# A list schedule of attention computed with other lengths and weights, and a maxima lead of four units

## What was changed

The assumed lengths, several weights of the ranking and `DEEP` get other values. The cost of `values` now depends on the piece before it on TensorE: 0.23 us are added unless that piece was also `values`. Most pieces end 0.1 us later than their engine is free. `DEEP` also sizes the rotating buffers of the maxima (`part`, `neg`, `nd1`, `nd2`, `M3`). No instruction of the kernel is added or taken away by hand; which engine copies a stack may differ.

```diff
-DEEP = 5
+DEEP = 4
...
-LENGTH = {"rotate": 0.75, "take_v": 0.4, "cast_h": 1.28, "cast_m": 1.28, "sub1": 1.45, "sub2": 1.6, "stats": 2.2, "root": 1.5,
-          "norm": 1.1, "apply": 0.6, "rank": 2.0, "take": 0.62}
-COPIES = {"cast_h": 2.8, "cast_m": 1.5}
-TURNED = {"turn": (0.3, 0.68), "turn_out": (0.3, 0.69), "project": (1.75, 0.69), "turn_x": (0.3, 0.69), "logits": (0.3, 0.25),
-          "shift": (0.25, 0.4)}
+LENGTH = {"rotate": 0.73, "take_v": 0.35, "cast_h": 1.22, "cast_m": 1.22, "sub1": 1.41, "sub2": 1.6, "stats": 2.0, "root": 1.5,
+          "norm": 1.1, "apply": 0.55, "rank": 2.0, "take": 0.54}
+COPIES = {"cast_h": 3.5, "cast_m": 1.45}
+TURNED = {"turn": (0.44, 0.6), "turn_out": (0.44, 0.61), "project": (1.75, 0.62), "turn_x": (0.44, 0.61), "logits": (1.78, 0.2),
+          "shift": (0.25, 0.35)}
...
-    STACK_LEAD, URGENT = 30, 0.2
-    NEAR, AGE = 0.1, 0.1
-    SCORES, VALUES, STACKS, REST, SHIFT, TURN = 0.5, 3.0, 0.9, 3.0, -3.0, -2.0
-    order, banks, on_dve = [], {}, []
+    STACK_LEAD, URGENT = 30, 0.05
+    NEAR, AGE = 0.1, 0.05
+    SCORES, VALUES, STACKS, REST, SHIFT, TURN = 0.56, 4.82, 0.52, 1.98, -3.0, -1.4
+    order, banks, on_dve, on_pe = [], {}, [], [None]
...
-        kind = e[0]
+        kind, before = e[0], on_pe[-1]
+        if kind not in BEGINS:
+            on_pe.append(kind)
...
-            t = run("PE", at, 0.45) + PASSED
-            if max(t, free["DVE"]) + 0.62 <= max(t, free["ACT"]) + 1.0:
+            t = run("PE", at, 0.54) + PASSED
+            if max(t, free["DVE"]) + 0.61 <= max(t, free["ACT"]) + 0.96:
                 on_dve.append(e)
-                end[e] = run("DVE", t, 0.62)
+                end[e] = run("DVE", t, 0.61) + 0.1
             else:
-                end[e] = run("ACT", t, 1.0)
+                end[e] = run("ACT", t, 0.96) + 0.1
...
-            end[e] = run("DVE", t, 0.08 + 0.00104 * w if diag else 0.16 + 0.54 * len(pieces)) + 0.05
+            end[e] = run("DVE", t, 0.075 + 0.00105 * w if diag else 1.14) + 0.1
...
-            end[e] = run("ACT", run("PE", at, width(e[1]) * COLUMN + 0.005) + PASSED, 0.17 + width(e[1]) / 1200) + 0.05
+            end[e] = run("ACT", run("PE", at, width(e[1]) * COLUMN + 0.005) + PASSED, 0.11 + 0.00084 * width(e[1])) + 0.1
...
-            end[e] = run("PE", at, 0.14 + width(e[1]) * 4 * COLUMN) + 0.1
+            end[e] = run("PE", at, 0.23 * (before != "values") + width(e[1]) * 4 * COLUMN) + 0.2
         elif kind in TURNED:
             turn, copy = TURNED[kind]
-            end[e] = run("DVE", run("PE", at, turn) + PASSED, copy)
+            end[e] = run("DVE", run("PE", at, turn) + PASSED, copy) + 0.1
```

## The program it belongs to

```python
x = x + _L0_attn_ref(_layernorm(x), Wq, Wk, Wv, Wp)   # 16 query heads, 4 key/value heads, head size 16, RoPE, causal
x = x + _L0_ffn_ref(_layernorm(x), gate_w, w_gate_up, w_down, shared_gate_up, shared_down)   # 16 experts, top 2

scores = jnp.einsum('bkgtd,bksd->bkgts', Qg, K) * scale
scores = jnp.where(causal, scores, jnp.finfo(scores.dtype).min)
attn = jax.nn.softmax(scores, axis=-1)
out = jnp.einsum('bkgts,bksd->bkgtd', attn, V)
...
return out @ Wp.T
```

## Baseline

| | before |
|---|---|
| median time of 3 runs | 771.36 us (771.29 to 771.58) |
| the profiled execution's own time | 771.7 us |
| its span in the trace | 769.9 us |
| TensorE (PE) busy, of the span | 706.0 us, 92% |
| VectorE (DVE) busy | 540.0 us, 70% |
| ScalarE (ACT) busy | 423.7 us, 55% |
| GpSimd (POOL) busy | 179.3 us, 23% |
| DMA, mean over the span | 45 GB/s |

### Its profile

How to read it: one execution, slowest core, us unless ns; L and a number is a source line. 1 busy time by engine, 2 the same in 40 slices (tenths; PEclk the granted TensorE clock), 3 DMA queues, 4 the chain that set the end, 5 groups by cost and what they waited for, 6 DMA issues and landing times. The chain is left out here.

```text
span 769.9 us, 13136 instructions
## 1 busy us (share of the span) xinstructions
PE 706.0 (92%) x4221; PEld 349.3 (45%) x4222; DVE 540.0 (70%) x1305; ACT 423.7 (55%) x891; POOL 179.3 (23%) x285
## 2 busy tenths in 40 slices
PE   7766999999989999899999999998999999999992
PEld 5431433435343333323424323324467767777771
DVE  6799888988888888877788878813245744444428
ACT  5530667857767767377686676787732322222220
POOL 2533011110001010100101002112200157777730
PEclk9985899999999999999999999999999999999997
DMA  6000000000000000000000000000185022323328
GB/s 211 1 0 0 3 1 2 2 1 2 1 30 1 1 2 1 1 1 1 2 1 29 1 1 2 3 2 1 66 317 124 10 74 103 102 102 102 102 85 290
DMA packets 15002, 34.32 MB, mean 45 GB/s; under 512 B 2475, under 2 KB 9291, under 8 KB 14731
## 3 DMA queue, kind: packets, MB, share of 16 engines
q1 hardware_dynamic: 8323, 19.19, 7.5%
q0 software_dynamic: 4512, 12.33, 4.9%
q10 hardware_dynamic: 2112, 2.10, 0.8%
HBM read 23.05 MB, written 10.35 MB: 43 GB/s over the span
## 5 line engine op out<-in xcount | busy, mean ns | idle before, releaser
L864 ACT ACTIVATE probs<-ps 128x512 f32<-128x512 f32 (+3 forms) x640 | 299.8, 537 | 116.0 <-PE ps L1437 112.2
L1131 DVE TENSOR_REDUCE part<-ps 128x2 f32<-128x1024 f32 x192 | 230.2, 1220 | 48.6 <-PE ps L1417 47.0
L1417 PE MATMUL ps<-big 96*128 96x512 bf16 (+3 forms) x640 | 187.8, 363 | 18.6 <-DVE part L1131 11.3
L1437 PE MATMUL ps<-big 99*128 99x512 bf16 (+3 forms) x640 | 188.1, 353 | 8.4 <-ACT probs L864 6.5
L1451 PE MATMUL ps<-probs,V 128*32 128x512 f32 (+3 forms) x1280 | 150.3, 543 | 0.3 <-POOL probs L710 0.3
L1417 PEld LDWEIGHTS ps<-big 96*128 96x128 bf16 x640 | 52.8, 98 | 149.1 <-issue 51.7
L1137 DVE CUSTOM_DVE_ANT_0 unread<-ps,maskq 128x128 f32<-128x128 f32 (+3 forms) x256 | 114.3, 484 | 6.7 <-PE ps L1417 5.1
L1437 PEld LDWEIGHTS ps<-big 99*128 99x128 bf16 x640 | 59.6, 98 | 108.6 <-ACT probs L864 64.5
L710 POOL TENSOR_SCALAR_AFFINE_SELECT probs<-probs 128x512 f32<-128x512 f32 x64 | 40.6, 635 | 286.5 <-ACT probs L864 285.5
L1529 PE MATMUL ps<-big,probs 128*128 x188 | 63.3, 459 | 0.0
L723 POOL DMA_INDIRECT probs<-xd,tok_i x47 | 45.6, 970 | 74.9 <-DVE tok_i L1042 55.7
(11 more groups left out here) (160 smaller groups left out, 688.7 us busy)
## 6 DMA issues: line engine op xcount, KB each, us to landing
big<-wgu SPq DMA_DIRECT2D x1, 5632.0 KB
xn<-ys SPq DMA_DIRECT2D x16, 256.0 KB, 4.7
big<-wdn SPq DMA_DIRECT2D x1, 2816.0 KB
x_sb<-x SPq DMA_DIRECT2D x4, 512.0 KB, 7.0
xd<-xn ACTq DMA_DIRECT2D x4, 512.0 KB, 3.1
out<-x_sb SPq DMA_DIRECT2D x8, 256.0 KB, 3.5
big<-shift_rows SPq DMA_DIRECT2D x64, 3.0 KB
probs<-xd,tok_i POOLq DMA_INDIRECT x47
```

The source lines that it names most:

```text
L864: act.activation(probs[:, m % PSLOT, h, lo:CW], ps[:, SCB + (GH * m + h) % SBANKS, lo:CW], ACT.Exp, scale=SCALE).then_inc(exp_done, 1)
L1131: dve.tensor_reduce(rows, ps[:, BANK[e]:BANK[e] + 2, :], AX.X, ALU.max).then_inc(used, 1)
L1417: s = pe.matmul(ps[:, BANK[e] + i, 0:w], Qs[0:KROW, GH * g + hh, t:t + P], Ks[0:KROW, g, CW * k:CW * k + w], start=True, stop=True)
L1437: pe.matmul(ps[:, SCB + n % SBANKS, lo:CW], Ks[0:SROW, g, P * j:P * j + P], Qs[0:SROW, GH * g + h, CW * c + lo:CW * (c + 1)], start=True, ...
```

## Expected

The prediction took TensorE and VectorE together to bound the kernel from about 28 to 560 us, with TensorE's order setting the end. It summed 771.4 - 8 + 3 = 766.4 us and predicted 766.5 us, range 757 to 777.

## Timing with the edit

The kernel now needs 0.57% less time.

| | before | after |
|---|---|---|
| median time | 771.33 us (769.74 to 771.58, 4 runs) | 766.07 us (765.66 to 768.61, 4 runs) |
| ratio to before | | 0.9943, 95% interval 0.9918 to 0.9968 |
| the profiled execution's own time, span | 771.7, 769.9 us | 768.6, 766.8 us |

The change makes the kernel 0.6% faster. The profiled execution of after is the slowest of its four; it shows 3.1 us of the 5.3.

What follows compares the result with a forecast made beforehand.

Steps and rivals of the forecast that it cites:

- About 40 visits to the values fall away, 8 us less.: TensorE's switches into and out of values, about 28 to 560 us: 40 visits saved at 0.2 us each, 8 us less.
- ScalarE waits 3 us more for later values.: In the attention, later values free the three slots of `probs` later, so ScalarE waits: 3 us taken back.
- The shorter lead costs nothing.: Some maxima are left for the stretch from 480 us, where VectorE is busy only 21.2 of 40 us: no cost.
- The clock of 0.82 in 60 to 120 us stays.: In the stretch 60 to 120 us the clock is at 0.82 and was expected to stay there.
- The strongest way to the other side: ScalarE starves, 777 us.: Paired values starve ScalarE in about 60 of 160 steps, 0.15 us each: 777 us; slower by over 0.2% had chance 0.27.

## Looking back

### Why the prediction came out right, and which step failed

The predicted time of 766.5 us and the direction held, with 766.07 us measured and a ratio of 0.9943 (0.9918 to 0.9968). The step that carried the sum did not, so the close match is luck. The sum was 8 us less for saved visits and 3 us back for ScalarE. What the profiled execution shows is no visit saved, 6.5 us less of TensorE's waits, and 3.6 us more of halved clock; the last two were no terms of the sum.

**The main cause.** The new ranking weights are the gain, three lines of the change: alone on the old kernel they take 763.9 us, 0.9904 of before, while the new lengths alone cost (1.0042, 1.0012 to 1.0073) and the shorter lead alone does nothing (1.0006, 0.9985 to 1.0027). Most of what they do is seen in TensorE's waits during the attention. Added up from the starts of the matmuls, these fell from 50.6 to 44.1 us in the whole change and to 45.8 us with the weights alone, while the columns to be streamed stayed at 404.8 us. With the weights alone the attention took 7.7 us less: 4.8 us of it are waits, the halved clock is the same (15.8 and 15.7 us), and the other 3.0 us are short pauses and the start. Each of these sums is from one profiled execution. The loss of the lengths alone goes with the clock: in the profiled execution the halved clock cost 25.1 us in place of 15.7 us, and the attention took 7.7 us more.

**"About 40 visits to the values fall away, 8 us less."** This step failed. The prediction priced each change of TensorE to and from the values (the multiplication of the probabilities with V) and expected the new order to join the steps. TensorE visits the values 158 times for 160 steps in both orders, and the switches cost 33.9 us before and 34.1 us after: the term was 0 and not -8 us. The price read from the timeline, some 0.23 us for a visit, was sound, but a price in the schedule, and a later rank for the values, do not make the steps follow one another. A likely reason, not tried, is that with only three slots for the probabilities there is little to pair. The count could have been had from the computed order; it was guessed.

**"ScalarE waits 3 us more for later values."** Its idle time ahead of all exponentials released by score matmuls rose from 112.2 to 120.9 us, yet this did not set the time. The gaps over 1.7 us between exponentials add up to 60.7 us before and 48.1 us in the whole change. A kernel with all new weights but that of the scores had 57.1 us of them and was still at 0.9913; the whole change without REST, a weight explained below, had the least of the three, 45.4 us, and was at 0.9981. ScalarE's gaps are no measure of the time here; TensorE's own waits and the halved clock together follow it better.

**"The shorter lead costs nothing."** Not refuted. The whole change with the old lead took 764.4 us, 0.9903 (0.9875 to 0.9931), beside 766.1 us with the new one, 0.9943; the intervals overlap. The trace does show a new stop: VectorE idles for 24.6 us up to 510 us and then takes the last unit's maxima among the last values. TensorE did not wait longer for that (44.1 us in the attention, 43.9 us with the old lead). The attention took 4.2 us more than with the old lead, and the halved clock cost 4.3 us more, nearly all of it in 530 to 560 us, where TensorE was granted 0.77 in place of 1.00. Whether the late maxima brought that is open.

**"The clock of 0.82 in 60 to 120 us stays."** It fell to 0.72. In 530 to 560 us, of which the prediction said nothing, it fell from 0.94 to 0.77. The halved clock cost 19.3 us of the attention in place of 15.7 us, so 3.6 us of the gain were given back in the profiled execution. In 80 to 95 us TensorE was granted 0.96 before and 0.53 after, with nearly the same busy time, 13.97 and 13.90 us.

**"The strongest way to the other side: ScalarE starves, 777 us."** The condition, paired values, never came. But starvation of ScalarE is real in a neighbouring order. With the stacks ranked earlier and nothing else changed the kernel took 775.7 us, 1.0036 (1.0011 to 1.0062): the turn of a finished chunk's heads was put off by 286 pieces, no exponential ran for 23.5 us, and TensorE lost the 7 us of column time that it had been ahead at 400 us. Such a hole does not decide alone, as two of the quick orders have one of 14 to 16 us.

**What carries the gain among the weights.** No weight tried alone gives it. REST (3.0 to 1.98: the rank of the projections, turned heads and logits of a finished chunk) gave nothing alone, 0.9994 (0.9972 to 1.0016). Ranking the stacks (turned blocks of queries and keys) earlier and nothing else cost 0.36%. All new weights but that of the scores, an order that differs by few pieces from stacks with REST (which was not run), gave 0.9913 (0.9881 to 0.9944). All new weights without those of the stacks gave 0.9922 (0.9897 to 0.9947). The whole change without REST kept 0.9981 (0.9963 to 0.9999). The cautious reading, argued and not shown, is that work drawn forward pays only if the work behind a finished chunk is not pushed back by it. The chain behind that was seen in the order with the stacks alone. Why the change without REST is slow, though it has no such hole, is open in part; its profiled execution has 3.9 us more of waits and 1.5 us more of halved clock than the whole change, and beside the kernel before it has 2.6 us less of waits and 5.1 us more of halved clock, so that the clock takes what the order saves. Whether VALUES or SCORES stands in for the stacks was not tried. Single differences of 0.2 to 0.4% between neighbouring orders are about the size of the intervals here.

### What to carry to other kernels

Before a term is put on a schedule's change, count in the computed order whether the thing that is priced (here the visits to the values) changes at all. New lengths did not by themselves make a faster kernel: the gain came with the weights, with the old lengths as well as with the new. Before an order is judged by its time, look at the granted clock, which can differ by more than the effect that is sought. In a rank that draws one stream forward, look for the low-ranked piece at the head of a chain of buffers, since it can hold back all that follows: here 23.5 us without an exponential.

### What the hardware showed that was not expected

Different orders of the same work were granted different clocks, early in the attention and in its last stretch. This repeats over executions: the mean granted clock was 0.959 in 28 of the kernel before and 0.960 in ten with the new weights alone, but 0.949 in ten with the new lengths alone, 0.954 in ten of the whole change without REST and 0.955 in four of the whole change. What in an order brings it about is open. In the profiled executions the halved clock cost between 11.0 us (new weights without the stacks') and 25.1 us (new lengths alone), as much as the whole effect of the change, and more than the difference between most of the kernels compared.
